# One step of a four-layer conditional kernel, reordered: TensorE runs down, scores, attend, up, keys, turn, first layer, output

## The diff under test

The orders of all four engines change. TensorE's output projection of batch i moves from the next step to the end of this one, behind the first layer, so that down, scores and attend (tiles 32 columns wide) stand in a row, and keys, turn, first layer and output projection (tiles 128 columns wide) too. The last steps keep the old place. ScalarE's z moves to the start of the step and put_parameters (the tile pa) behind relu and r; the store goes ahead of mask_probs. On GpSimd make_x2 goes ahead of make_wk, and make_x3 from behind probs to ahead of scale_down and probs. On VectorE the softmax's sum and inverse go behind turn_attended and make_x1, and take_keys ahead of make_out and turn_probs.

```diff
@@ TensorE, step(i, j)
+                late = i >= B - 3
                 if i == B:
                     out_proj(i - 1, (j + 1) % 2)
...
                     down_and_l3_in(i + 4, j % 2, i - 2, j % 2)
                 if has(i + 1):
                     scores(i + 1, (j + 1) % 2)
+                if late and i < B - 1:
+                    out_proj(i - 1, (j + 1) % 2)
+                if late and has(i):
+                    attend(i, j % 2)
                 if i == B - 1:
-                    attend(i, j % 2)
-                if has(i - 1) and i < B:
                     out_proj(i - 1, (j + 1) % 2)
-                if has(i) and i < B - 1:
+                if not late:
                     attend(i, j % 2)
                 if has(i + 4) or has(i - 2):
                     up_and_l3_out(i + 4, i - 2)
...
                 if has(i + 4):
                     l1(i + 4)
+                if i < B - 4:
+                    out_proj(i, j % 2)
@@ ScalarE, step(i, j)
-                if isinstance(i, int) and i == B:
+                if isinstance(i, int) and i == 1:
+                    first_demodulation()
+                late = isinstance(i, int) and i >= B - 3
+                if has(i - 1) and not late or isinstance(i, int) and i == B:
                     z(i - 1, (j + 1) % 2)
-                if has(i + 4):
-                    put_parameters(i + 4)
                 if has(i + 4):
                     relu(i + 4)
                 if has(i - 2):
                     r(i - 2, j % 2)
                 if has(i + 4):
+                    put_parameters(i + 4)
+                if has(i + 4):
                     make_w1(i + 4)
                 if has(i + 1):
                     exp(i + 1)
-                if isinstance(i, int) and i == 1:
-                    first_demodulation()
-                if has(i - 1) and not (isinstance(i, int) and i == B):
+                if late and i < B:
                     z(i - 1, (j + 1) % 2)
...
                 if has(i):
                     take_turned(i)
-                if has(i + 1):
-                    mask_probs(i + 1)
                 if has(i - 2):
                     store(i - 2, j % 2)
+                if has(i + 1):
+                    mask_probs(i + 1)
                 if has(i + 4):
                     y(i + 4)
@@ GpSimd, step(i, j)
+                if has(i + 3) and not (isinstance(i, int) and i == 0):
+                    make_x2(i + 3, (j + 3) % UNROLL)
                 if has(i + 4):
                     make_wk(i + 4, j % 2)
-                if has(i + 3) and not (isinstance(i, int) and i == 0):
-                    make_x2(i + 3, (j + 3) % UNROLL)
                 if isinstance(i, int) and i == 1:
                     decoder_bias(1)
+                if has(i - 1):
+                    make_x3(i - 1, (j - 1) % UNROLL, (j + 1) % 2)
                 if has(i + 5):
                     scale_down(i + 5, (j + 1) % 2)
                 if has(i + 1):
                     probs(i + 1)
-                if has(i - 1):
-                    make_x3(i - 1, (j - 1) % UNROLL, (j + 1) % 2)
                 if has(i + 5):
                     scale_up(i + 5, (j + 1) % 2)
@@ VectorE, step(i, j)
-                if has(i + 1):
-                    softmax_sum(i + 1)
-                    softmax_inverse(i + 1)
                 if has(i):
                     turn_attended(i)
                 if has(i + 4):
                     make_x1(i + 4, j % 2)
+                if has(i + 1):
+                    softmax_sum(i + 1)
+                    softmax_inverse(i + 1)
+                if has(i + 3):
+                    take_keys(i + 3)
                 if has(i - 2):
                     make_out(i - 2, j % 2)
                 if has(i + 1):
                     turn_probs(i + 1)
                 if has(i + 3):
-                    take_keys(i + 3)
                     turn_keys(i + 3, (j + 1) % 2)
                     turn_values(i + 3, (j + 1) % 2)
```

More of the change, by code:

```diff
@@ L715, in step @@
                     take_turned(i)
+                if has(i - 2):
+                    store(i - 2, j % 2)
                 if has(i + 1):
                     mask_probs(i + 1)
-                if has(i - 2):
-                    store(i - 2, j % 2)
                 if has(i + 4):
```

## The program it belongs to

```
dg, db, ug, ub = cond @ down_gamma, down_beta, up_gamma, up_beta
x = x + [ relu(x @ (down_project*dg + db)) @ (up_project*ug + ub) + x ]            # layer 0
s = cond @ affine_w.T / sqrt(128) + affine_b                                       # layer 1
x = x + clip((x*s) @ weight.T * rsqrt(sum((weight*s)**2) + eps) + bias, -256, 256)
kx = modulated_linear(x, cond, k_w, k_b)        # layer 2; 16 heads of 16
A  = softmax(kx_h . kx_j / 4)                   # head against head, within one position
x = x + modulated_linear(A @ kx, cond, o_w, o_b)
U = (cond @ W_dec + b_dec).reshape(257, 30)     # layer 3
x = x + x @ (U @ V)[:-1] + (U @ V)[-1]
```

## Baseline

| | |
|---|---|
| device time, median of 3 | 368.44 us (367.9 to 372.44) |
| profiled execution: device time, span | 369.69 us, 367.9 us |
| TensorE busy over the span | 350.4 us (95%) |
| VectorE, ScalarE, GpSimd busy | 280.5, 282.8, 257.0 us (76, 77, 70%) |
| busy in the 100 us from 100 to 200: TensorE, VectorE, ScalarE, GpSimd | 100.00, 81.89, 85.62, 78.73 us |
| granted clock from 0 to 340 us | 1.00 |

### Its profile

The page is one execution under the profiler, slowest core; times in us unless marked ns, Lnnn a source line. Parts: engine busy times, 40 slices in busy tenths (PEclk is TensorE's granted clock), DMA queues, the critical chain, the costliest instruction groups (busy, mean ns, idle before and its releaser), DMA issues.

```text
span 367.9 us, 14851 instructions
## 1 busy us (share of the span) xinstructions
PE 350.4 (95%) x5714; PEld 267.3 (73%) x5714; DVE 280.5 (76%) x422; ACT 282.8 (77%) x597; POOL 257.0 (70%) x291
## 2 busy tenths in 40 slices
PE   4999888999999999999999999999999999999874
PEld 3466657777787787778777777787778877777652
DVE  1579978888888888887878888888888788888521
ACT  1725766898888888888889888888888889867652
POOL 6654679877777787788778777778788877723211
PEclk9999999999999999999999999999999999999898
DMA  7974554465565656554555565565655555332311
GB/s 210 344 297 142 175 168 121 136 194 194 161 193 182 194 178 193 184 186 147 173 170 191 167 181 183 190 197 180 192 179 154 182 163 178 117 117 75 103 59 57
DMA packets 45497, 62.60 MB, mean 170 GB/s; under 512 B 6877, under 2 KB 23771, under 8 KB 45435
## 3 DMA queue, kind: packets, MB, share of 16 engines
q1 hardware_dynamic: 39530, 49.05, 43.7%
q10 hardware_dynamic: 5904, 12.67, 9.2%
HBM read 36.41 MB, written 16.89 MB: 145 GB/s over the span
## 4 chain that ended last, share of the span: by engine, by line
PE 82%; DVE 5%; issue 4%; DMA 3%; POOL 3%; ACT 2%; SPq 0%; ACTq 0%; DVEq 0%; POOLq 0%
PE ps_k L456 16%; PE ps_k L412 15%; PE ps L400 13%; PE ps_g L437 8%; PE ps_f L384 8%; PE ps_g L424 8%; PE ps_h L363 7%; PE ps_g L446 4%; DMA w3s<-w3T 2%; DMA bc<-rows_dram 1%; PE ps_g L389 1%; PE ps_h L368 1%; DVE vt L962 1%; DVE su L993 1%; POOL pb_all L746 1%
## 5 line engine op out<-in xcount | busy, mean ns | idle before, releaser
L766 POOL TENSOR_TENSOR wk<-w3s,bc 128x512 f32<-128x512 f32 x28 | 35.6, 1273 | 50.1 <-ACT pa L575 50.1
L456 PE MATMUL ps_k<-su,wo 128*128 128x256 f32 x256 | 64.3, 393 | 1.1 <-ACT wo L612 1.1
L412 PE MATMUL ps_k<-wk,x 128*128 128x256 f32 x256 | 63.7, 392 | 1.0 <-ACT su L651 1.0
L400 PE MATMUL ps<-x,w 128*128 128x256 f32 x256 | 60.7, 380 | 0.0
L412 PEld LDWEIGHTS ps_k<-wk,x 128*128 128x128 f32 x256 | 46.0, 189 | 16.7 <-issue 11.7
L456 PEld LDWEIGHTS ps_k<-su,wo 128*128 128x128 f32 x256 | 46.2, 190 | 9.4 <-ACT wo L612 1.3
L400 PEld LDWEIGHTS ps<-x,w 128*128 128x128 f32 x256 | 46.3, 190 | 6.1 <-issue 0.8
L740 POOL TENSOR_TENSOR x<-x,yc 128x512 f32<-128x512 f32 x32 | 41.2, 1286 | 13.2 <-DVE yc L941 13.2
L424 PE MATMUL ps_g<-bk,km 128*32 128x64 f32 x2048 | 45.7, 223 | 0.0
L752 POOL TENSOR_TENSOR su<-su,sinv 128x512 f32<-128x512 f32 x32 | 33.5, 1047 | 15.5 <-DVE sinv L982 15.5
L633 ACT ACTIVATE am<-pt,pair 128x512 f32<-128x512 f32 x64 | 42.7, 717 | 1.9 <-DVE pt L987 1.9
(11 more groups left out here) (110 smaller groups left out, 719.7 us busy)
## 6 DMA issues: line engine op xcount, KB each, us to landing
bc<-rows_dram SPq DMA_DIRECT2D x30, 448.0 KB, 3.9
xin<-xT SPq DMA_DIRECT2D x32, 256.0 KB, 2.7
bk<-ct SPq DMA_DIRECT2D x128, 64.0 KB
v_dram<-vt SPq DMA_DIRECT2D x32, 256.0 KB, 2.2
bv<-v_dram SPq DMA_DIRECT2D x128, 64.0 KB, 2.1
outT<-su ACTq DMA_DIRECT2D x32, 256.0 KB, 3.4
su<-wdec ACTq DMA_DIRECT2D x7, 480.0 KB, 5.4
w3s<-w3T SPq DMA_DIRECT2D x1, 768.0 KB, 6.7
```

The costliest lines, as they stand in the source:

```text
L400: mm = pe.matmul(ps_1[:, o * S:(o + 1) * S], w1[:, c, o * P:(o + 1) * P], x1[:, c * S:(c + 1) * S], start=(c == 0), stop=(c == C - 1), ski ...
L412: mm = pe.matmul(ps_k[:, a * D:(a + 1) * D], x2[:, slot, c * S + a * P:c * S + (a + 1) * P], wk[:, par, c, :], start=(c == 0), stop=(c == ...
L456: mm = pe.matmul(ps_o[:, o * S:(o + 1) * S], wo[:, par, c, o * P:(o + 1) * P], ot[:, c * S:(c + 1) * S], start=(c == 0), stop=(c == C - 1) ...
L766: pool.tensor_tensor(wk[:, par, :, :], wks[:, :, :], bc[:, par, R_DK:R_DK + D].unsqueeze(1).to_broadcast([P, C, D]), ALU.mult).then_inc(wk ...
```

## Timing with the edit

Slower: a run takes 3.1% more time than it did.

The changed kernel takes 380.87 us (median of 4, 380.31 to 381.36) against 368.59 us before: a ratio of 1.0308, 95% interval 1.0262 to 1.0353 (the two medians alone give 1.033). The forecast was 380 us, range 370 to 386. In this document medians and ranges cover all executions of a kernel, and ratios leave out the slow ones, which take over 1.5% longer than the fastest of the same kernel.

A forecast was written before the change was run, and what follows sets the result against it. TensorE alone bounded the 10.00 us step; a ring through the other engines would make it about 10.45 us. Over some 26 steps that adds 11.7 us: 368.4 + 11.7 = 380 us, range 370 to 386.

The forecast's parts named there:

- The ring: Waits from one ScalarE pa to the next through GpSimd, VectorE and ScalarE: 10.45 us, making the step about 10.45.
- What bounded the kernel before: Steady state before the change: TensorE alone, busy for all of the 10.00 us step, other engines 14 to 21% spare.
- What TensorE gains: TensorE's reordered stages: about 0.22 us from output projection behind first layer, perhaps 0.1 from scores into attend; step 9.7 to 9.8.
- The old ring: Waits before the change, with make_x2 instead of make_x3 and without z, relu, r: under 9 us, hidden beneath TensorE.
- make_x2 outside the ring: GpSimd's make_x2 was claimed to run while ScalarE does z to r, adding nothing to the 10.45 us.
- Start and tail: The parts before and behind the steady steps, taken as even; the whole 11.7 us came from some 26 steps.
- The other side: A looser link than read in the engines' waits leaves TensorE the bound at 9.75 us a step: 6.5 us saved, 362 us.

## Afterwards

### Why the prediction was right, and where it was not

The main cause: the change makes TensorE's own step shorter, 9.68 us instead of 10.00, and at the same time closes a ring of waits through ScalarE, GpSimd and VectorE that takes 10.41 us to go round. The ring wins. With GpSimd's scale_down (0.95 us) alone moved from between make_x3 and probs to behind probs, and everything else of the change kept, the kernel took 363.91 us instead of 380.87, and TensorE was busy for 100.00 of 100 us again instead of 94.41. With 0.41 us of idle work added ahead of scale_down the step grew from 10.43 to 10.84 us.

- **What bounded the kernel before.** The prediction said TensorE alone. That held: the step was 10.00 us, and TensorE was busy for all of it.
- **What TensorE gains.** Predicted: 0.22 us a step from output projection behind first layer, perhaps 0.1 more from scores and attend side by side. Measured in an undisturbed step of the new order: first layer 1.73 us (1.82 before), output projection 1.82 (1.93), down with scores 1.78 (1.89), the others within 0.01. The whole is 9.68 against 10.00 us, 0.32 less, at the upper end of what was predicted; the predicted step of 9.7 to 9.8 us was a little too long. The Trainium skill states in "TensorEngine Tiling (Array Packing)", Key Properties, that changing the tiling mode drains TensorE. The trace agrees with a cost of that kind: two changes fewer between 128 and 32 columns in a step, 0.32 us less, about 0.1 us at each of three of the four stages that lost a change ahead of or behind them. No run changed the tile widths and nothing else.
- **The ring.** The prediction followed ScalarE's y, z, relu, r and pa, GpSimd's wk, x3, wd and probs, and the transpose and the mask of the probabilities, and added eleven distances of the old trace: 10.45 us. In the new trace they add up to 10.41 us, and the turn of the probabilities on VectorE recurs after exactly 10.41 us; the mean over 24 steps, with a few disturbed ones among them, is 10.43. No single term was off by more than 0.02 us. One of them was right by luck: 1.09 us from probs to the operation that waits for it was read from rows in which the next GpSimd operation starts after 1.01 us, and the new trace has 1.09. The old ring, put at under 9 us, adds up to about 9.1 in the old trace, because y to pa takes 1.19 us there and not the 0.92 of y's two halves; it was still below TensorE's 10.00. The Trainium skill states in "PSUM — Partial Sum Buffer", Engine vs sequencer instructions, that the queues of ScalarE, VectorE and GpSimd are strictly first in, first out. The trace agrees: in one step of the slower kernel probs starts only at 209.82 us, behind x3 and wd, although the inverse sum, its last input, was ready at 208.23.
- **make_x2 outside the ring: right, but by 0.18 us.** The prediction said that z, relu, r ahead of pa and x3 ahead of probs lengthen the ring, and that x2 runs beside it. In 19 of 22 steady steps that is what happens: wk starts 0.07 to 0.08 us after pa ends, 2.96 us behind y. But x2 now stands ahead of wk and waits for clip (VectorE's limit on y), and the way y, clip, x2, wk is nearly as long: with pa put back ahead of z it set the step, at 2.78 us in most steps, and the kernel still took 377.79 us, its step 10.21 us instead of 10.41. So z, relu and r ahead of pa cost 0.20 us a step, not the 1.8 us that they take on ScalarE. The prediction named no margin for x2.
- **Start and tail, and luck.** The prediction took start and tail as even. The start cost 3.2 us more and the tail about 2 less, 1.1 together. The steady part, predicted as 26 steps of 0.45, 11.7 us, was 24 steps of 0.43, 10.2 us. The span grew by 11.3 us. That the total comes so close to 11.7 is in part luck, as the two errors cancel.
- **The other side.** The counter-case was a loose link in the ring, TensorE at 9.75 us and 362 us. With the ring cut short by scale_down's 0.95 us the kernel took 363.91 us, so the price of that case was near, and only its condition did not come about.

Rivals: had TensorE's new order itself been slow, nothing on GpSimd could have brought the kernel below its old time; it was brought to 363.91 us. With make_x3 put back behind probs instead, the undisturbed step also fell to 9.68 us, but the kernel took 370.78 us, as long as before the change (ratio 1.002, 0.9979 to 1.0061). Two things in the trace account for it. TensorE stopped in the middle of attend at several batches (the mean step was 9.91 us). And the part behind the steady steps took 59.7 us instead of the 55.0 with scale_down moved: three times the first half of layer 3 waits for x3, 1.27, 2.44 and 2.43 us, and each time it starts 0.10 us after x3 ends. What causes the stops stays open.

### What to carry to other kernels

When a new order makes the bounding engine faster, look for the next bound as a ring, not as a sum of busy time: go from one operation of an engine through its successors and the semaphores back to the same operation one step later, add the distances from start to start, and compare with the step. Then look for a second branch between the same two points before promising what moving an operation out of the ring will give: here it left 0.20 us of an apparent 1.8. In such a ring an operation that is not needed yet costs its full length (0.41 us added ahead of probs made each step 0.41 us longer, on an engine busy 75% of the time), and moving one out gives back its length only down to the next bound (0.95 us moved, 0.63 gained).

### What the runs showed of the hardware

- A change of TensorE between 128x128 and 128x32 tiles costs something like 0.16 us. This is an estimate: 0.32 us a step for two changes fewer, with TensorE busy without a gap in both orders; no run had the width of the tiles as its only difference.
- TensorE stopped in the middle of the 64 small matmuls of attend for up to 1.53 us, with no releaser in the trace and no wait for a semaphore between these matmuls in the code. The longest stop came at the same place in three kernels: at the thirteenth batch, behind the first 14 matmuls, 1.53 us in the changed kernel, 1.46 with make_x3 behind probs, 0.80 with scale_down behind probs. Between 60 and 325 us the kernel before showed no such stop. The cause is open and wasn't tried.
- Durations of the same operation carry over between orders: GpSimd's wk, x3, wd and probs took 1.27 to 1.28, 1.09, 0.46 and 1.04 to 1.05 us in both kernels.
